# Scores and causal maxima contracted over the rows that hold data

**Profiler page.** One profiled execution on the slowest core, in us unless ns is written; L12 is line 12 of the kernel. 1 busy time (PEld: TensorE's weight loads), 2 busy tenths in 40 slices (PEclk: granted clock), 3 DMA queues, 4 the chain that ended last, 5 costly groups with the idle time before them and its releaser, 6 DMA issues. The chain is left out here.

```text
span 577.6 us, 6869 instructions; the slowest of 8 cores (568.0 to 577.6 us)
## 1 busy us (share of the span) xinstructions
PE 384.6 (67%) x2063; PEld 163.6 (28%) x2063; DVE 418.2 (72%) x968; ACT 313.3 (54%) x781; POOL 175.7 (30%) x244
## 2 busy tenths in 40 slices
PE   0428787685868708988577847787276637587665
PEld 0212112121334304443132202123134402364344
DVE  6748998986688606684289938887698689926774
ACT  1109998997344405565488948995223434323133
POOL 6300521120023302243101200102355388923452
PEclk9858999988879959999899979899569755579588
DMA  4141042005200410001410141000010000000001
GB/s 114 58 110 62 0 115 90 23 1 133 79 9 31 123 69 2 2 2 56 115 51 2 55 109 56 0 2 0 14 43 0 0 0 2 0 0 2 0 1 36
DMA packets 16502, 22.61 MB, mean 39 GB/s; under 512 B 2767, under 2 KB 12882, under 8 KB 16466
## 3 DMA queue, kind: packets, MB, share of 16 engines
q1 hardware_dynamic: 16466, 22.18, 13.3%
HBM read 16.74 MB, written 5.24 MB: 38 GB/s over the span
## 5 line engine op out<-in xcount | busy, mean ns | idle before, releaser
L582 ACT ACTIVATE exps<-scores_ring,f_negmax 128x512 f32<-128x512 f32 x256 | 172.8, 706 | 39.7 <-DVE f_negmax L770 38.5
L770 DVE TENSOR_REDUCE f_negmax<-scores_ring 128x1 f32<-128x512 f32 x256 | 160.2, 680 | 40.3 <-PE scores_ring L964 38.7
L964 PE MATMUL scores_ring<-qs,ks 125*128 125x512 bf16 x256 | 91.3, 406 | 52.4 <-ACT exps L582 29.6
L856 DVE TENSOR_REDUCE a_mx<-bank 128x1 f32<-128x128 f32 (+3 forms) x128 | 56.7, 485 | 42.9 <-PE bank L1001 42.5
L979 PE MATMUL bank<-exps,f_vs 128*32 128x512 f32 x512 | 70.0, 631 | 0.1
L499 POOL TENSOR_TENSOR f_vs<-f_v,f_inv 128x64 f32<-128x64 f32 x32 | 9.4, 294 | 187.6 <-DVE f_inv L777 187.6
L964 PEld LDWEIGHTS scores_ring<-qs,ks 125*128 125x128 bf16 x256 | 21.7, 99 | 147.4 <-ACT exps L582 111.2
L650 ACT ACTIVATE exps<-scores_ring 128x896 f32<-128x896 f32 (+1 forms) x64 | 42.4, 702 | 38.7 <-PE scores_ring L1024 38.2
L582 ACT ACTIVATION_READ_ACCUMULATOR exps<-scores_ring,f_negmax 128x1 f32 x256 | 57.4, 224 | 0.0
L999 PE MATMUL bank<-ks,qs 125*128 125x128 bf16 (+3 forms) x128 | 35.9, 318 | 11.7 <-DMA ks<-scratch_k 7.5
L1024 PE MATMUL scores_ring<-qs,ks 128*128 128x512 bf16 (+3 forms) x128 | 27.9, 318 | 21.6 <-DMA qs<-a_mrows 17.4
(11 more groups left out here) (229 smaller groups left out, 709.9 us busy)
## 6 DMA issues: line engine op xcount, KB each, us to landing
qs<-scratch_q SPq DMA_DIRECT2D x24, 288.0 KB
ks<-scratch_k SPq DMA_DIRECT2D x24, 288.0 KB
scratch_q<-parts_q SPq DMA_DIRECT2D x6, 384.0 KB, 3.1
scratch_k<-parts_k SPq DMA_DIRECT2D x18, 128.0 KB
x<-in_L_attn_x SPq DMA_DIRECT2D x2, 256.0 KB, 3.8
out<-x SPq DMA_DIRECT2D x2, 256.0 KB, 2.3
qs<-a_mrows SPq DMA_DIRECT2D x24, 4.0 KB
s_wfc<-in_L_attn_fc_w SPq DMA_DIRECT2D x1, 256.0 KB, 3.3
```

The source lines that it names most:

```text
L582: act.activation(pt[q % NBUF][:, j, i * SEQ:(i + 1) * SEQ], ps_ring[:, r % RING, :], ACT.Exp, bias=f_negmax[:, r % 16:r % 16 + 1], accum_o ...
L770: dve.tensor_reduce(f_negmax[:, r % 16:r % 16 + 1], ps_ring[:, r % RING, :], AX.X, ALU.max, negate=True).then_inc(f_max_done, 1)
L856: dve.tensor_reduce(a_mx[:, g % 2, t, h:h + 1], ps_max[i][:, 0:(t + 1) * P], AX.X, ALU.max).then_inc(a_max_done, 1)
L964: pe.matmul(ps_ring[:, r % RING, :], ks[b][0:MROW, h, kb * P:(kb + 1) * P], qs[b][0:MROW, h, :], start=True, stop=True).then_inc(f_sc_pe, 1)
```

**Starting point.**

- median of the timed runs: 578.09 us
- the profiled execution, span of its slowest core: 577.6 us (cores 568.0 to 577.6)
- TensorE busy: 384.6 us (67%)
- VectorE busy: 418.2 us (72%)
- ScalarE busy: 313.3 us (54%)
- GpSimd busy: 175.7 us (30%)
- mean granted TensorE clock: 0.834 of full on that core, 0.834 to 0.846 on all

**Task.**

```python
x = x + 0.5 * ffn(layernorm(x))      # full softmax(q k^T / sqrt(128)) v, then Wo, l2, Wff, l2, gelu
x = x + attn(layernorm(x))           # causal softmax(q k^T / sqrt(8)) v, then the output projection
x = x + 0.5 * ffn(layernorm(x))      # as the first
...                                  # fp4 feed-forward, linear attention with MLP, fp4 feed-forward
```

**Change tried.** The three rows of the maxima move from 125 to 72, right behind the data. The products over `0:MROW` (full scores, causal maxima) now contract over 72 rows and the causal scores over 75. The zeroing of `qs` and `ks` goes, with its semaphore and the waits on it.

```diff
 SROWS = PARTS * PARTS * DH
-MROW = P - PARTS
+MROW = SROWS
...
 STAGE1_POOL = """
-    scale:0 pad:0 split_k:0 split_q:0 scale:1 zeros:0 values:0.0-2 split_k:1 split_q:1 pad:1 values:0.3-6
+    scale:0 split_k:0 split_q:0 scale:1 zeros:0 values:0.0-2 split_k:1 split_q:1 values:0.3-6
...
-        padded = sem("padded")
...
                 sp.wait_ge(minus_done, 1)
-                sp.wait_ge(padded, 2 * NB)
                 for t in ks:
-                    sp.dma_start(t[MROW:P, :, :], minus[:, :].unsqueeze(1).broadcast_to([PARTS, H, SEQ])).then_inc(minus_rows, 16)
+                    sp.dma_start(t[MROW:MROW + PARTS, :, :], minus[:, :].unsqueeze(1).broadcast_to([PARTS, H, SEQ])).then_inc(minus_rows, 16)
...
-                if layer == "f" and n < NB:
-                    sp.wait_ge(padded, 2 * (n + 1))
...
-            def pad(b):
-
-                for t in (qs[b], ks[b]):
-                    pool.memset(t[:, :, :].bitcast(U32), 0).then_inc(padded, 1)
...
-                if step == "pad":
-                    pad(n)
...
-                    last = pe.matmul(dst, ks[n][:, h, kb * P:(kb + 1) * P], qs[n][:, h, first:SEQ],
+                    last = pe.matmul(dst, ks[n][0:MROW + PARTS, h, kb * P:(kb + 1) * P], qs[n][0:MROW + PARTS, h, first:SEQ],
                                      start=True, stop=True)
```

**Forecast.** The prediction took ScalarE to pace the loop, with TensorE close behind and taking over if its clock fell. From 578.1 us it took 8.8 for start and wait and added 17 for the clock: 586 us, range 568 to 599.

**After the run.** Run time went up by 2.5%.

The changed kernel took 592.56 us (median of 4 runs, 590.64 to 596.47) against 578.23 us, a ratio of 1.0252 with a 95% interval of 1.0211 to 1.0292: slower by 14.3 us. Its profiled execution took 592.57 us, with a span of 590.1 us on the slowest core. The cores' mean clocks, 0.834 to 0.846 before, were 0.763 to 0.798.

The account below looks back on a forecast made before the run.

Parts of the forecast that it names:

- The price of a score does not fall with the rows: Score matmuls on TensorE: cutting the contracted rows saves no time per score, since its 512 columns stay.
- The start: First layer norm: four VectorE tiles beside GpSimd's first two memsets fall from 7.53 to about 1.2 us, starting 6.3 us sooner.
- The second sequence's wait for its stack: Second batch's scores: their 2.48 us wait for the transfer, held back by the second pair of memsets, goes.
- the case that rows do not matter: Strongest opposing case: rows leave TensorE's clock alone, both gains stay whole, 569.3 us; any faster result had chance 0.42.
- The clock does not follow busy time alone: TensorE's granted clock: scores and maxima keeping 72 rows at work instead of 125 may lower it; size only estimated.
- How much of it reaches the end: Full-attention and causal stages: an eighth of TensorE's work at half clock adds about 31 us, 17 reaching the end.
- Where it falls: Causal stage: TensorE, busy 72.66 of 90 us at clock 0.96, has no slack, so a lower grant makes the loop TensorE's.

**Why the change made the kernel slower, and what the prediction had right and wrong.**

The main cause is TensorE's clock. Fewer rows contracted in the score products lower the clock that TensorE is granted, and where it runs at the half clock it is slower than ScalarE, which otherwise sets the pace. With the cut to 72 and 75 rows alone, the zeroing left as it was, the kernel took 598.0 us against 577.4: the rows cost 20.7 us, and the cores' mean clock fell from 0.844 to 0.785. With all rows kept and the zeroing moved off the path it took 569.3 us: the zeroing had cost 8.0 us. The change does both, and came out 14.3 us slower (592.56 against 578.23).

**The price of a score does not fall with the rows.** The forecast said so, and it held: 376 ns at the least, 389 to 390 at the median and 634 at the most, with 125 and with 72 rows.

**The start.** The forecast took 6.3 us from four VectorE tiles held up by GpSimd's memsets. They took 7.53 us before and 1.12 after, 6.4 us less; over the eight cores the first score came at 38.9 to 42.8 us before and at 31.5 to 34.6 after. The Trainium skill describes such a wait in "SBUF — State Buffer", section "SBUF: two separate sides": VectorE in its two-port modes and GpSimd share a port pair, which one holds for a whole instruction. The trace agrees: one tile took 6.96 us and ended with the second of two memsets that ran back to back from 6.85 to 13.8 us, and without GpSimd's memsets there the four took 1.12 us. In which mode VectorE ran no run shows.

**The second sequence's wait for its stack**, 2.48 us, was to go. In the kernel with zeroing off the path no such wait is left between 60 and 100 us. Start and wait together were put at 8.8 us; 8.0 were measured with all rows kept, and the time was 569.3 us, which the prediction gave for the case that rows do not matter; that the two agree to the tenth is luck, as the kernel before took 577.4 us there and not 578.1.

**The clock does not follow busy time alone**, the forecast said, from full clock with TensorE busy 10.03 of 11 us and half clock with 12.54 of 15. It held more strikingly than it was put: after the change TensorE was busy up to 9.94 of 10 us on the slowest core and stayed at 0.50 for the first 40 us of scores, where before it was busy 7.73 of 10 us at 1.00. The half clock itself makes it busier, so its higher share does not explain the lower clock; the rows are what was changed. The Trainium skill describes, in "TensorE: Matmul & The Clock Gate", section "The HAM clock gate (the "warmup" mystery)", a clock that rises once TensorE has been busy. These windows differ from that: with TensorE busier than before, the clock was lower, and the contracted rows made the difference. The added rows are zeros, so it is not the data in them that counts.

**How much of it reaches the end is the step that missed in size.** The forecast let an eighth of TensorE's work fall to the half clock, 31 us more, and 17 of them reach the end. As a mean of the eight cores TensorE's busy time rose by 29.1 us (383.9 to 413.0), so the 31 were near, though no row had given the eighth. But 20.7 us reached the end with the rows cut alone. That is 3.7 of the 6.6 us between the forecast of 586 and the measured time; 0.8 us are the smaller gain from the early start, and some 2 us no run separates from what two sessions differ by.

**Where it falls was only partly right.** The forecast found TensorE without slack in the causal stage, from a window of 225 to 315 us at a clock of 0.96. That window was misread: scores of the second full attention begin at 284.8 us in it, and the whole causal stage, 147.0 to 291.6 us, had a clock of 0.88 with TensorE busy 107.7 of 144.6 us. With its products cut to fewer rows that stage did become longer, by 5.5 us as a mean of the cores. But most of the loss lies in full attention: with its scores alone cut to 72 rows the kernel took 594.2 us, 16.8 of the 20.7 us, and the causal stage stayed at 0.88. What mattered was the pace there at the half clock: two scores and eight value products took 0.60 and 1.06 us at full clock, 1.03 and 1.94 at half. So on the slowest core of that kernel TensorE's 77.1 us of the first full attention became 95.4 and passed ScalarE's 91.9. On the other cores that stage lost less (2.8 us as a mean of all eight in the changed kernel), and the second full attention more (8.4 us).

What stays open is the law, and why rows of zeros count at all: 93 and 96 rows lost 7.3 us, 72 and 75 lost 20.7. From 40 to 100 us the clock was 0.68 on one core and 0.97 on another in the same execution of the changed kernel, so the loss also differs from core to core, for a reason that no run shows, and the slowest of eight sets the time.

**What to carry to other kernels.**

Rows of zeros in a contraction cost TensorE no time of their own here and held up its clock: before taking such rows out, look at the granted clock in the stages where TensorE is second in pace, and work out what those stages take where it falls to the half clock. Look at all cores, since the slowest showed the first stage at its worst. When one change removes both a cost and such a help, test the two apart; here the best of both, all rows kept and the zeroing done by an idle engine, was faster than either kernel. And a VectorE instruction much longer than its like (7.53 us for four tiles, 1.12 without the memsets) points to what GpSimd does beside it.

**What the runs showed of the hardware.**

- The same product over 125, 93 and 72 rows has the same length (376 ns at the least, 389, 389 and 390 at the median, 634 at the most), but the clock, as a mean of cores and executions, was 0.844, 0.825 and 0.785, with nothing else changed but where the rows of the maxima stand.
- The half clock can last: on one core of eight it held for 40 us in which TensorE was busy between 9.12 and 9.94 of every 10 us. The other seven were at 1.00 in 10 us of the same stretch, with TensorE busy 7.74 to 8.27 us of them.
- Four VectorE tiles took 7.53 us beside two GpSimd memsets of 3.51 us, and one of them alone 6.96 us, over both memsets. With ScalarE writing the same bytes, in 3.60 us each and for 0.5 us beside the tiles, they took 1.11 us.
